# Unrolled groups, two mixes ahead, and conditions in SBUF in a mixed LoRA feed-forward kernel

## What was changed

Every group is written out on every engine. `x_now` and the copy into it are gone: mix reads `x_all`. There are two banks for the mix's output, four block-diagonal matrices and three pairs of high and low parts, and mix runs two groups ahead. The conditions are loaded to SBUF by one DMA, and registers are loaded from there; VectorE places two of the first four blocks. All x loads are issued ahead of the stores, the first three between the weights, on SyncE's queue. The matmuls of `project` and `base` stand in another order, and GpSimd makes two of the four low parts of `base_w`.

```diff
-        x_now = sb("x_now", [P, T])
-        blocks = sb("blocks", [P, P])
-
-        y_hi = [sb(f"y_hi{i}", [P, TC, P], F32R) for i in range(2)]
-        y_lo = [sb(f"y_lo{i}", [P, TC, P], F32R) for i in range(2)]
+        blocks = sb("blocks", [P, BLOCK_BUFS, P])
+        y_hi = [sb(f"y_hi{i}", [P, TC, P], F32R) for i in range(Y_BUFS)]
+        y_lo = [sb(f"y_lo{i}", [P, TC, P], F32R) for i in range(Y_BUFS)]
...
+            def load_x(g):
+                sp.dma_start(x_all[:, g, :], x_g[g]).then_inc(x_loaded[g], 16)
...
+            sp.dma_start(mix_w[:], mix_weights).then_inc(mix_w_loaded, 16)
+            load_x(0)
+            load_hl(0)
+            load_x(1)
+            load_hl(1)
+            load_x(2)
             for k in range(TC):
-                if k == TC - 1:
-                    load(0, 1)
                 sp.dma_start(base_w[:, k, :], base_v[:, k, :]).then_inc(base_w_loaded[k], 16)
+            load_x(3)
             sp.dma_start(lb[0:EK], lora_b_v).then_inc(lb_loaded, 16)
-            load(0, 0)
-            for g in range(2, AHEAD):
-                load(g // 2, g % 2)
-            with sp.Fori(0, (GROUPS - AHEAD) // 2) as half:
-                load(half + AHEAD // 2, 0)
-                store(half, 0)
-                load(half + AHEAD // 2, 1)
-                store(half, 1)
-            for g in range(GROUPS - AHEAD, GROUPS - 1):
-                store(g // 2, g % 2)
-            for n in range(2):
-                cols = slice(n * D_OUT // 2, (n + 1) * D_OUT // 2)
+            for g in range(4, GROUPS):
+                load_x(g)
...
-            def place(g):
-
-                pool.load(pick_regs, cond_g[bass.ds(g, 1), :])
+            def place(g, b0):
+                pool.load(pick_regs, cond[0:1, g * BATCHES:(g + 1) * BATCHES])
                 picks = [pool.snap(r, min_val=0, max_val=NUM_COND - 1) for r in pick_regs]
-
-                pool.wait_ge(blocks_zeroed, 1)
-                if isinstance(g, int) and g == 0:
+                if g == 0:
+                    pool.wait_ge(blocks_zeroed, 1)
                     pool.wait_ge(mix_w_loaded, 16)
-                else:
-                    pool.wait_ge(mixed, g)
-                for b, pick in enumerate(picks):
+                if g >= BLOCK_BUFS:
+                    pool.wait_ge(mixed, g - BLOCK_BUFS + 1)
+                for b in range(b0, BATCHES):
                     own = slice(b * C, (b + 1) * C)
-                    last = nc.gpsimd.tensor_copy(blocks[own, own],
-                                                 mix_w[own, bass.ds(pick, 1), :].rearrange("p a d -> p (a d)"))
+                    last = nc.gpsimd.tensor_copy(blocks[own, g % BLOCK_BUFS, own],
+                                                 mix_w[own, bass.ds(picks[b], 1), :].rearrange("p a d -> p (a d)"))
                 last.then_inc(blocks_placed, 1)
...
-            place(0)
-            place(1)
-            pool.wait_ge(blocks_placed, 2)
-
-            pool.wait_ge(base_w_hi_ready, TC)
-            nc.gpsimd.tensor_tensor(base_w_lo[:, TC - 1, :], base_w[:, TC - 1, :],
-                                    base_w_hi[:, TC - 1, :].bitcast(F32), ALU.subtract
-                                    ).then_inc(base_w_last_lo_ready, 1)
-            pool.wait_ge(base_w_last_lo_ready, 1)
-            with pool.Fori(2, GROUPS) as g:
-                place(g)
+            pool.wait_ge(cond_loaded, 16)
+            place(0, 2)
+            place(1, 0)
+            place(2, 0)
+            pool.wait_ge(blocks_placed, 3)
+            for k in range(POOL_LO):
+                pool.wait_ge(base_w_hi_ready, k + 1)
+                nc.gpsimd.tensor_tensor(base_w_lo[:, k, :], base_w[:, k, :], base_w_hi[:, k, :].bitcast(F32),
+                                        ALU.subtract).then_inc(base_w_lo_pool_ready, 1)
+            pool.wait_ge(base_w_lo_pool_ready, POOL_LO)
+            for g in range(3, GROUPS):
+                place(g, 0)
...
-            act.dma_start(x_now[:], x_g[0]).then_inc(x_now_loaded, 16)
-
-            def stage(half, odd):
-
-                g = 2 * half + odd
-                act.wait_ge(x_loaded[odd], 16 * (half + 1))
-                act.wait_ge(mixed, g)
-                nc.scalar.copy(x_now[:], x_all[:, bass.ds(g, 1), :].rearrange("p a t -> p (a t)")
-                               ).then_inc(x_staged, 1)
-
-            def mixed_hi(g, odd):
-
+            act.dma_start(cond[:], cond_row).then_inc(cond_loaded, 16)
+
+            def mixed_hi(g):
                 act.wait_ge(mixed, g + 1)
-                if not isinstance(g, int) or g > 1:
-                    act.wait_ge(y_lo_ready, g - 1)
-                nc.scalar.copy(y_hi[odd][:], yT_ps[:]).then_inc(y_hi_ready, 1)
+                if g >= Y_BUFS:
+                    act.wait_ge(based, g - Y_BUFS + 1)
+                nc.scalar.copy(y_hi[g % Y_BUFS][:], yT_ps[g % 2][:]).then_inc(y_hi_ready, 1)
...
+            hl_w_split(0)
+            mixed_hi(0)
+            hl_w_split(1)
+            mixed_hi(1)
+            for k in range(TC):
+                base_w_split(k)
+            mixed_hi(2)
             gate_ratio(0)
-            mixed_hi(1, 1)
             act.wait_ge(lb_loaded, 16)
             nc.scalar.copy(lb_hi[0:EK], lb[0:EK]).then_inc(lb_hi_ready, 1)
-
-            def pair(half):
-                for odd in (0, 1):
-                    g = 2 * half + 1 + odd
-                    turned_hi(g - 1)
-                    stage(half + 1, odd)
-                    gate_ratio(g)
-                    mixed_hi(g + 1, odd)
-
-            pair(0)
-            with act.Fori(1, PAIRS) as half:
-                pair(half)
-            turned_hi(GROUPS - 2)
-            gate_ratio(GROUPS - 1)
-            turned_hi(GROUPS - 1)
+            turned_hi(0)
+            for g in range(1, GROUPS):
+                gate_ratio(g)
+                if g + 2 < GROUPS:
+                    mixed_hi(g + 2)
+                turned_hi(g)
...
+            pick_regs = [dve.alloc_register(f"dve_pick{b}") for b in range(BATCHES)]
+            dve.wait_ge(cond_loaded, 16)
+            dve.load(pick_regs, cond[0:1, 0:BATCHES])
+            picks = [dve.snap(r, min_val=0, max_val=NUM_COND - 1) for r in pick_regs[0:2]]
+            dve.wait_ge(blocks_zeroed, 1)
+            dve.wait_ge(mix_w_loaded, 16)
+            for b in range(2):
+                own = slice(b * C, (b + 1) * C)
+                last = nc.vector.tensor_copy(blocks[own, 0, own],
+                                             mix_w[own, bass.ds(picks[b], 1), :].rearrange("p a d -> p (a d)"))
+            last.then_inc(first_placed, 1)
+            hl_w_split(0)
+            mixed_lo(0)
+            hl_w_split(1)
+            mixed_lo(1)
             top_two(0)
+            base_w_split(2)
             gating(0)
-            mixed_lo(1, 1)
+            base_w_split(3)
+            mixed_lo(2)
             dve.wait_ge(lb_hi_ready, 1)
             nc.vector.tensor_tensor(lb_lo[0:EK], lb[0:EK], lb_hi[0:EK].bitcast(F32), ALU.subtract
                                     ).then_inc(lb_lo_ready, 1)
-
-            def pair(half):
-                for odd in (0, 1):
-                    g = 2 * half + 1 + odd
-                    turned_lo(g - 1)
-                    top_two(g)
-                    gating(g)
-                    mixed_lo(g + 1, odd)
-                    finish(half, odd)
-
-            pair(0)
-            with dve.Fori(1, PAIRS) as half:
-                pair(half)
-            turned_lo(GROUPS - 2)
-            top_two(GROUPS - 1)
-            gating(GROUPS - 1)
-            turned_lo(GROUPS - 1)
-            finish(GROUPS // 2 - 1, 0)
-            for n in range(2):
-                finish_part(n)
+            turned_lo(0)
+            for g in range(1, GROUPS):
+                top_two(g)
+                gating(g)
+                if g < LAST:
+                    finish(g - 1)
+                    if g + 2 < GROUPS:
+                        mixed_lo(g + 2)
+                    turned_lo(g)
+                else:
+                    turned_lo(g)
+                    finish(g - 1)
+            finish_part(0, 1, left)
+            finish_part(1, 2, right)
...
             def mix(g):
-
-                if isinstance(g, int) and g == 0:
-                    pe.wait_ge(x_now_loaded, 16)
-                else:
-                    pe.wait_ge(x_staged, g)
+                pe.wait_ge(x_loaded[g], 16)
                 pe.wait_ge(blocks_placed, g + 1)
-                if not isinstance(g, int) or g > 0:
-                    pe.wait_ge(y_hi_ready, g)
-                    pe.wait_ge(y_lo_ready, g)
+                if g == 0:
+                    pe.wait_ge(first_placed, 1)
+                if g > 1:
+                    pe.wait_ge(y_lo_ready, g - 1)
                 for k in range(TC):
-                    last = nc.tensor.matmul(yT_ps[:, k, :], x_now[:, k * P:(k + 1) * P], blocks[:],
-                                            start=True, stop=True)
```

(250 more changed lines are left out.)

21 lines of the change are left out of this document (10 added, 11 removed).

## The computation

```python
W = weights[condition]                      # (64, 32, 32), one of 16 matrices per batch
y = einsum('bct,bcd->bdt', x, W)            # x (64, 32, 512)
xf = y.reshape(2048, 512)
base = xf @ base_W.T                        # 512 x 512
logits = xf @ gate_W.T                      # 28 experts
top_vals, top_idx = top_k(logits, 2)
gate = zeros(2048, 28).at[rows, top_idx].add(softmax(top_vals))
h = einsum('nd,erd->ner', xf, lora_A) * (gate * 2)[:, :, None]   # rank 8
out = x + (base + einsum('ner,eor->no', h, lora_B)).reshape(x.shape)
```

## Baseline

| what | before |
|---|---|
| time, median of 3 (lowest to highest) | 123.76 us (123.46 to 124.36) |
| span of the profiled execution | 120.8 us |
| TensorE matmuls busy | 113.0 us, 94% |
| VectorE busy | 61.7 us, 51% |
| ScalarE busy | 36.5 us, 30% |
| GpSimd busy | 15.6 us, 13% |
| chain that ended last | PE 91%, GpSimd's sequencer (POOLq) 4% |

### Profiler output for the unedited kernel

One profiled execution on the slowest core, in us unless ns is written; L12 is line 12 of the kernel. 1 busy time (PEld: TensorE's weight loads), 2 busy tenths in 40 slices (PEclk: granted clock), 3 DMA queues, 4 the chain that ended last, 5 costly groups with the idle time before them and its releaser, 6 DMA issues.

```text
span 120.8 us, 2403 instructions
## 1 busy us (share of the span) xinstructions
PE 113.0 (94%) x666; PEld 97.7 (81%) x666; DVE 61.7 (51%) x203; ACT 36.5 (30%) x89; POOL 15.6 (13%) x73
## 2 busy tenths in 40 slices
PE   5637999999999999999999999999999999999991
PEld 2136888898888888888988888888889888888990
DVE  1044748562745556373627455563736274555641
ACT  4226545141314141231413141412314131413110
POOL 3032420201102020202011020202020110200000
DMA  1996620031230505040221305040313210020204
GB/s 38 388 386 206 174 87 0 5 112 62 77 99 0 174 3 169 5 165 9 88 85 47 132 0 174 0 174 0 120 54 96 78 57 30 0 87 0 87 18 156
DMA packets 6404, 10.99 MB, mean 91 GB/s; under 512 B 672, under 2 KB 1440, under 8 KB 6400
## 3 DMA queue, kind: packets, MB, share of 16 engines
q1 hardware_dynamic: 6256, 10.68, 26.2%
q10 hardware_dynamic: 144, 0.26, 0.6%
HBM read 6.74 MB, written 4.19 MB: 91 GB/s over the span
## 4 chain that ended last, share of the span: by engine, by line
PE 91%; POOLq 4%; POOL 1%; issue 1%; ACT 0%; DVE 0%
PE out_ps L429 19%; PE out_ps L431 18%; PE out_ps L430 18%; PE yT_ps L444 13%; PE hl_ps L456 7%; PE hl_ps L463 6%; PE hl_ps L460 6%; POOLq L204 4%; PE gT_ps L491 3%; POOL blocks L214 1%; ACT y_hi L259 0%; DVE result L383 0%; POOL ident L222 0%; POOL ident L219 0%; POOLq L214 0%
## 5 line engine op out<-in xcount | busy, mean ns | idle before, releaser
L319 DVE TENSOR_TENSOR y_lo<-yT_ps,y_hi 128x512 fp32r<-128x512 f32 x16 | 11.1, 692 | 33.0 <-ACT y_hi L259 33.0
L429 PE MATMUL out_ps<-base_w_hi,y_hi 128*128 128x512 f32 (+1 forms) x68 | 26.2, 386 | 0.0
L431 PE MATMUL out_ps<-base_w_hi,y_lo 128*128 128x512 f32 (+1 forms) x68 | 25.7, 378 | 0.0
L430 PE MATMUL out_ps<-base_w_lo,y_hi 128*128 128x512 f32 (+1 forms) x68 | 25.6, 377 | 0.0
L214 POOL COPY blocks<-mix_w 32x32 f32 x64 | 13.2, 206 | 85.7 <-PE yT_ps L444 78.7
L259 ACT CAST y_hi<-yT_ps 128x512 fp32r<-128x512 f32 x16 | 9.4, 587 | 41.0 <-PE yT_ps L444 41.0
L444 PEld LDWEIGHTS yT_ps<-blocks,x_now 128*128 128x128 f32 x128 | 17.5, 199 | 5.2 <-issue 4.0
L444 PE MATMUL yT_ps<-blocks,x_now 128*128 128x128 f32 x128 | 17.8, 284 | 3.2 <-POOL blocks L214 3.2
L456 PE MATMUL hl_ps<-hl_w_hi,y_hi 128*128 128x252 f32 x64 | 17.8, 311 | 0.7 <-ACT y_hi L259 0.7
L460 PE MATMUL hl_ps<-hl_w_lo,y_hi 128*128 128x252 f32 x64 | 16.3, 287 | 0.0
L431 PEld LDWEIGHTS out_ps<-base_w_hi,y_lo 128*128 128x128 f32 x68 | 12.8, 188 | 2.7
(11 more groups left out here) (39 smaller groups left out, 108.2 us busy)
## 6 DMA issues: line engine op xcount, KB each, us to landing
x_all<-x SPq DMA_DIRECT2D x16, 256.0 KB, 2.6
out<-result SPq DMA_DIRECT2D x15, 256.0 KB, 2.0
base_w<-base_wT SPq DMA_DIRECT2D x4, 256.0 KB, 4.8
hl_w<-hl_wT SPq DMA_DIRECT2D x2, 252.0 KB, 4.2
lb<-lora_b SPq DMA_DIRECT2D x1, 448.0 KB, 6.7
x_now<-x ACTq DMA_DIRECT2D x1, 256.0 KB, 4.0
mix_w<-mix_weights SPq DMA_DIRECT2D x1, 256.0 KB, 3.8
out<-result SPq DMA_DIRECT2D x2, 128.0 KB, 1.7
```

The lines of the kernel that those rows point to most:

```text
L319: nc.vector.tensor_tensor(y_lo[odd][:], yT_ps[:], y_hi[odd][:].bitcast(F32), ALU.subtract).then_inc(y_lo_ready, 1)
L429: nc.tensor.matmul(dst, hi, w_hi, start=start, stop=False)
L430: nc.tensor.matmul(dst, hi, w_lo, start=False, stop=False)
L431: return nc.tensor.matmul(dst, lo, w_hi, start=False, stop=stop)
```

## Timing with the edit

Change in run time: -3.8%.

| | before | after |
|---|---|---|
| time, median (lowest to highest) | 123.72 us (123.46 to 124.36) | 119.14 us (118.71 to 120.17) |
| ratio after/before, 95% interval | | 0.9618 (0.9554 to 0.9681) |
| span of the profiled execution | 120.8 us | 117.3 us |
| TensorE busy in the span | 113.0 us | 112.4 us |
| first mix begins / first transpose on the chain | 8.04 / 17.52 us | 4.58 / 14.69 us |

The change gained 4.6 us. The two profiled spans show 3.5 us of it, and all of that lies ahead of the last transpose (115.08 - 111.54 = 3.54 us). From there to the end both spans take the same time, 5.7 and 5.8 us. A ratio here compares the fast runs of both kernels alone, so it is not quite the quotient of the medians.

What follows compares the result with a forecast made beforehand. TensorE was taken to bound the rounds, so only the start could move: 2.6 us plus a 0.89 us mix, about 3.5 us, with a few tenths possible from TensorE's rate; net 123.76 - 3.8 = 120.0 us, range 118.2 to 121.8.

Steps and rivals of the forecast that it cites:

- TensorE sets the pace and its rounds don't change: Rounds from the second group on: TensorE busy for all 6.67 us, matmuls only reordered, so rounds stay at 6.67 us.
- the ScalarE copy of x: Copy into x_now in the rounds: hidden under matmuls, so removing it is worth nothing by itself.
- The first mix starts 2.6 us sooner, at 5.4 us: At the start: conditions in SBUF and copies shared with VectorE move the first mix from 8.04 to about 5.4 us.
- A few tenths from TensorE's rate: At the start: a few tenths of a us more may come if TensorE reaches its fast rate earlier.
- Mix of group 2 leaves a later round, 0.89 us: Group 2's mix is done before the first transpose, taking one 0.89 us mix out of a later round.
- GpSimd's low parts of base_w may hold the first base: At the start, a counter-effect: GpSimd prepares two of its four low parts, which may hold the first base; unsized.
- base_w landing no earlier than before: At the start, counted against the gain: base_w lands no earlier than it did; no separate size.
- Late code as the way to the other side: Unrolled code fetched late stalls TensorE 0.3 us in each of 16 rounds: about 125 us; slower by over 1%: 0.06.
- the forecast's terms: Earlier first mix 2.6 us and group 2's mix 0.89 us, about 3.5 us in all; net gain called 3.8 us.

## Looking back

### Why the prediction was right on the direction and short on the size

The forecast was 120.0 us, a gain of 3.8 us; the change gave 119.14 us, a gain of 4.6 us (ratio 0.9618, 0.9554 to 0.9681).

**Main cause: GpSimd no longer reads the conditions from memory into registers.** In the kernel before, group 0's registers took two reads at the head of the chain, 2.64 us for the tensor's address and 1.87 us for the values, and TensorE waited 3.2 us for the first blocks. From SBUF the first such load took 0.52 us and the later ones from 0.31 us on. With that part of the change alone (conditions to SBUF by one DMA, loops, orders and x_now as before) the kernel took 118.67 us on the chip where the whole change took 118.91 us and the kernel before 123.73 us. With it alone undone in the changed kernel, it took 126.19 us beside 124.33 us of the kernel before.

**TensorE sets the pace and its rounds don't change: right.** A round is 6.67 us before and after, with the ScalarE copy of x and without it, so in the rounds the copy was worth nothing, as said. With the conditions alone in SBUF it does come onto the chain at the start, for 0.63 us ahead of group 1's mix. The loops written out alone gave 123.64 us against 124.33 us, 0.9961 (0.9917 to 1.0006), no difference that this could measure.

**The first mix starts 2.6 us sooner, at 5.4 us: the step that was mis-sized.** It started at 4.58 us, 3.46 us sooner, right behind the warm-up matmuls. The forecast took mix_w's 3.8 us from issue to landing from the kernel before; there x's first group was issued at the same moment on another queue. With only the small load of conditions beside it at first and x's first group issued 0.44 us behind, mix_w landed in 2.7 us. The Trainium skill, "Trainium Kernel Development and Optimization", section "Key Constraints", says that DMAs issued from different engines' queues share the same 16 DMA engines and interleave; the two traces agree with it, 2.7 us against 3.8 us, though no run changed this alone.

**A few tenths from TensorE's rate: undersized, then lost in a wait.** With 3.2 us of idling ahead of it the first mix of the kernel before took 2.05 us and the first project 2.72 us (10.76 to 13.48 us). In the whole change the first mix still took 1.89 us, but the second mix took 1.16 us and the first project 1.67 us (7.54 to 9.21 us). Yet from first mix to first transpose it needed 14.69 - 4.58 = 10.11 us, the kernel before 17.52 - 8.04 = 9.48 us, as group 2's mix and a wait for base_w, told below, came in. With the conditions alone in SBUF it was 13.04 - 4.95 = 8.09 us, so there 1.39 us came on top of the 3.09 us earlier start; the first mix took 1.16 us in that execution and 1.87 us in the other one that was profiled.

**Mix of group 2 leaves a later round, 0.89 us: right, a little smaller.** With mix one group ahead again the first transpose hardly moved (14.83 against 14.69 us), and from there to the last one the trace needed 0.72 us more.

**GpSimd's low parts of base_w may hold the first base: the right place, the wrong engine.** TensorE waited 0.8 us, but for VectorE's last low part, made only after the gates of group 0, for which ScalarE's ratio came late (11.93 us) behind base_w's casts and group 2's mix. The forecast didn't follow ScalarE's new order. And it had base_w landing no earlier than before, but in the new order of the loads base_w landed later, behind x: its last part was issued at 5.26 us and landed at 10.99 us, against 4.17 and 9.89 us with the conditions alone in SBUF on the same chip (the kernel before issued it at 4.20 us, and no part took over 5.5 us). This is where the gain of running ahead went: beside the conditions alone, the whole change reached its first transpose 1.77 us later, 1.10 us of it by base_w's landing, and saved 0.78 us in the rounds. No run put the order of the loads or ScalarE's order back alone, so what each would give is not shown.

**Late code as the way to the other side: did not come.** The span has no TensorE wait after the start. The Trainium skill, "Runtime: NRT & Kernel Launch", section "Instruction fetch mechanics", says that the sequencer fetches the next page of straight code while it executes the present one, mostly hidden; this case agrees, with the written-out loops at 0.9961 of the time before.

**The sum.** The traces show 2.83 us at the first transpose and 0.71 us in the rounds, 3.5 us, near the forecast's terms. The medians show 4.6 us. About 0.2 us of the rest lies outside the spans: kernels with hardware loops ran 2.0 us longer than their spans, those without 1.8 us. The remainder comes, most likely, of the profiled execution of before being a quick one: a span of 120.8 us went with 122.88 us in a later series whose median was 123.73 us. Why the times of the kernel before range wider (122.88 to 124.35 us, against 118.75 to 119.47 us of the whole change beside it) is not shown. With only the loops written out, five executions with a mean granted clock of 0.97 took 123.0 to 123.2 us and five at 1.00 took 124.1 to 124.7 us, so TensorE's clock at the start may have a part in it, as may reads from memory of varying length.

### What to carry to other kernels

Small values that steer the kernel (indices, conditions) belong in SBUF by one early DMA, before the first engine loads them into registers: here that was worth all of 5 us, and on balance the rest of a large rewrite added nothing to it. When a change moves the start forward, follow each engine's new order and the order of the loads up to the first full output, as what was free time before becomes the next wait. And one profiled execution is not the median: compare its span with the times before taking a sum from it.
